# Earlier pair loads, an earlier first routing, and another opening order in a vision tower with a mixture of experts

## The edit

The tile for image pairs is made in the front and cleared there; the first two pairs are loaded at the end of the front, as soon as the tokens are stored, ahead of the barrier. Two tables say where the first groups go: first halves of groups 0 to 3 at steps 3, 5, 6 and 8 (before: 4, 6, 7, 9), second halves of groups 0 to 2 at steps 4, 6 and 8 (before: 6, 7, 9); all others stay. The store of the routed sums has a lag of 2 in place of 3. In the opening, ScalarE copies the row terms ahead of its second square in place of its fourth, GpSimd folds group 1 before it splits the position squares, and TensorE does the first convolution before the position squares.

```diff
+FIRST_HALF = {0: 3, 1: 5, 2: 6, 3: 8}
+SECOND_HALF = {0: 4, 1: 6, 2: 8}
+
+def step_of(g, lag, late):
+    if lag == 0:
+        return FIRST_HALF.get(g, place_of(g, late))
+    if lag == 1:
+        return SECOND_HALF.get(g, place_of(g + 1, late))
+    return place_of(g + lag, late)
...
+            elif isinstance(i, int):
+                for g in range(r_first, r_stop):
+                    if step_of(g, lag, late) == period * i + u:
+                        fn(g, g % 4, g // 4)
             elif third != 1:
-                g = 4 * i + (c - lag)
-                if not isinstance(g, int) or r_first <= g < r_stop:
-                    fn(g, (c - lag) % 4, i + (c - lag) // 4)
+                fn(4 * i + (c - lag), (c - lag) % 4, i + (c - lag) // 4)
...
+def load_pair(sp, h1d, h1s, h1_in, g, slot):
+    src = h1d[bass.ds(2 * g, 2), :, :].rearrange("b t d -> t b d")
+    sp.dma_start(h1s[:, slot, 0:4:2, :], src[0:HALF[0]]).then_inc(h1_in[slot], 16)
+    sp.dma_start(h1s[0:HALF[1], slot, 1:4:2, :], src[HALF[0]:T]).then_inc(h1_in[slot], 16)
...
             g.memset(c["mur"][:, :, :, :], 0.0).then_inc(s_zero, 1)
+            g.memset(c["h1s"][:, :, :, :], 0.0).then_inc(s_zero, 1)
...
-                if i == 3:
+                if i == 1:
                     a.wait_ge(s_gb, 1)
...
-                sp.wait_ge(yt_zero, 16 * GA)
                 sp.wait_ge(h1_out[0], 16 * (-(-GA // 2)))
                 sp.wait_ge(h1_out[1], 16 * (GA // 2))
+                for g in range(2):
+                    load_pair(sp, h1d, c["h1s"], c["h1_in"], g, g)
+                sp.wait_ge(yt_zero, 16 * GA)
...
                 fold(0, 0, 0)
                 split_rows(p)
+                fold(1, 1, 0)
                 split_squares(p)
-                fold(1, 1, 0)
...
                 mixed_values(pe)
+                conv_x(0, 0, 0)
                 position_squares(pe)
-                conv_x(0, 0, 0)
...
-            p.memset(h1s[:, :, :, :], 0.0).then_inc(n["s_h1"], 1)
...
-            load_h1(0, 0, 0)
-            load_h1(1, 1, 0)
...
-                ('r', 3, halves(store_h4))], 0, GR)
+                ('r', 2, halves(store_h4))], 0, GR)
```

More of the change, by code:

```diff
@@ L202, in build @@
         mur = sb("mur", [128, B, 2, 2])
+        h1s = sb("h1s", [128, 2, 4, D])
+        h1_in = [sem(f"h1_in{i}") for i in range(2)]
         front(nc, io, sb, bank, wide, dict(
             ident=ident, identb=identb, ones=ones, onesb=onesb, before=before, beforeb=beforeb,
-            eps_ln=eps_ln, tenth=tenth, wq=wq, fscale=fscale, mur=mur), h1d, gbd, ytk)
+            eps_ln=eps_ln, tenth=tenth, wq=wq, fscale=fscale, mur=mur, h1s=h1s, h1_in=h1_in), h1d, gbd, ytk)
         back(nc, io, sb, sem, bank, wide, dict(
             ident=ident, identb=identb, ones=ones, onesb=onesb, before=before, beforeb=beforeb,
-            wq=wq, fscale=fscale, mur=mur, eps_ln=eps_ln), h1d, h3d, h4d, xed, ytk, out)
+            wq=wq, fscale=fscale, mur=mur, eps_ln=eps_ln, h1s=h1s, h1_in=h1_in), h1d, h3d, h4d, xed, ytk, out)
+def load_pair(sp, h1d, h1s, h1_in, g, slot):
+    src = h1d[bass.ds(2 * g, 2), :, :].rearrange("b t d -> t b d")
+    sp.dma_start(h1s[:, slot, 0:4:2, :], src[0:HALF[0]]).then_inc(h1_in[slot], 16)
+    sp.dma_start(h1s[0:HALF[1], slot, 1:4:2, :], src[HALF[0]:T]).then_inc(h1_in[slot], 16)
 def front(nc, io, sb0, bank, wide, c, h1d, gbd, ytk):
@@ L576, in _ @@
                 store_squares(sp)
-                sp.wait_ge(s_zero, 2)
+                sp.wait_ge(s_zero, 3)
                 pipeline(sp, 0, GA, [(0, load_x), (0, load_gb), (2, clear), (7, store)], begin=2)
-                sp.wait_ge(yt_zero, 16 * GA)
                 sp.wait_ge(h1_out[0], 16 * (-(-GA // 2)))
                 sp.wait_ge(h1_out[1], 16 * (GA // 2))
+                for g in range(2):
+                    load_pair(sp, h1d, c["h1s"], c["h1_in"], g, g)
+                sp.wait_ge(yt_zero, 16 * GA)
             @block.gpsimd
@@ L879, in _ @@
                 v.wait_ge(s_mrT, 1)
-                v.wait_ge(s_zero, 2)
+                v.wait_ge(s_zero, 3)
                 mur = c["mur"]
@@ L967, in back @@
     uptob = sb("uptob", [128, 128], BF16)
-    h1s = sb_early("h1s", [128, 2, 4, D])
+    h1s, h1_in = c["h1s"], c["h1_in"]
     mrs = sb_early("mrs", [128, 2, 8])
@@ L1029, in back @@
     n = {}
-    for name in ("s_wt", "s_ws", "s_zr", "s_c", "upto_r", "s_c2", "s_h1",
+    for name in ("s_wt", "s_ws", "s_zr", "s_c", "upto_r", "s_c2",
                  "mrs_r", "xq_r", "q_r", "xqb_r", "qt_done", "xqT_r", "ffn_done", "h2_r", "bnc",
@@ L1040, in back @@
         n[name] = sem(name)
-    h1_in = [sem(f"h1_in{i}") for i in range(2)]
     h3_out = [sem(f"h3_out{i}") for i in range(2)]
@@ L1118, in load_h1 @@
                 after(sp, n["h2_r"], g - 1)
-                src = h1d[bass.ds(2 * g, 2), :, :].rearrange("b t d -> t b d")
-                sp.dma_start(h1s[:, slot, 0:4:2, :], src[0:HALF[0]]).then_inc(h1_in[slot], 16)
-                sp.dma_start(h1s[0:HALF[1], slot, 1:4:2, :], src[HALF[0]:T]).then_inc(h1_in[slot], 16)
+                load_pair(sp, h1d, h1s, h1_in, g, slot)
             def store_h3(g, slot, rnd):
@@ L1127, in store_h3 @@
                 sp.dma_start(dst[HALF[0]:T], h3[0:HALF[1], slot, 1:4:2, :]).then_inc(h3_out[slot], 16)
-            sp.wait_ge(n["s_h1"], 1)
             def load_h3(g, slot, rnd):
```

## What the kernel has to compute

```python
h = tokens(x)                       # 128 images, 10 shifted channels, norm, 8x8 patch conv: 169 tokens of 128
h = h + distance_attention(ln(h))   # softmax(scale / (|x - position| + 0.1)) over 256 positions
h = h + fp8_ffn(ln(h))              # one scale over all tokens: needs the largest |x|
h = h + softmax(ln(h) ln(h)^T * SCALE) ln(h)            # per image, 169 x 169
y = ln(h)
p, i = top_k(softmax(y @ router.T + bias), 6)           # 64 experts, 6 per token
h = h + shared_experts(y) / 2 + sum_k p_k * expert_{i_k}(y)   # capacity per expert, sums by token
```

## Where the time went without the edit

| what | before |
|---|---|
| time, median of 3 runs | 3404.18 us (3403.26 to 3407.26) |
| the profiled execution | 3409.52 us, its span 3407.7 us |
| busy TensorE / VectorE / ScalarE / GpSimd | 2485.6 / 2189.8 / 1659.2 / 2430.8 us |
| GpSimd's scatters, and its later spreads | 1014 and 1080 |
| first scatter starts | 681.55 us |
| last spread starts | 3369.37 us |

### One profiled run, no edit

How to read it: one execution, slowest core, us unless ns; L and a number is a source line. 1 busy time by engine, 2 the same in 40 slices (tenths; PEclk the granted TensorE clock), 3 DMA queues, 4 the chain that set the end, 5 groups by cost and what they waited for, 6 DMA issues and landing times. The chain is left out here.

```text
span 3407.7 us, 63255 instructions
## 1 busy us (share of the span) xinstructions
PE 2485.6 (73%) x14076; PEld 1881.6 (55%) x14077; DVE 2189.8 (64%) x7761; ACT 1659.2 (49%) x4362; POOL 2430.8 (71%) x2518
## 2 busy tenths in 40 slices
PE   5999995788777767667675377777777787777772
PEld 4877774454444434334443166666666676666761
DVE  6899997688876767767665344444444444677773
ACT  5988886556554545545553033333333333333331
POOL 4777772077777777777777777777777777777774
PEclk7999998566665667766666578888889878778785
DMA  7878773133332333323323254444444444799994
GB/s 293 274 267 271 261 265 107 35 98 104 104 105 92 102 96 101 101 91 101 98 93 95 74 132 127 127 126 113 111 112 112 113 112 113 240 305 304 306 285 166
DMA packets 401886, 522.41 MB, mean 153 GB/s; under 512 B 65596, under 2 KB 329490, under 8 KB 390514
## 3 DMA queue, kind: packets, MB, share of 16 engines
q1 hardware_dynamic: 318546, 373.60, 36.6%
q0 software_dynamic: 83232, 147.75, 12.5%
HBM read 257.02 MB, written 264.08 MB: 153 GB/s over the span
## 5 line engine op out<-in xcount | busy, mean ns | idle before, releaser
L1107 POOL DMA_INDIRECT ytk<-yo,idxy x1080 | 1051.9, 974 | 329.3 <-issue 326.3
L1098 POOL DMA_INDIRECT xed<-xr,idxs x1014 | 998.9, 985 | 392.0 <-issue 307.2
L1514 ACT ACTIVATE yo<-wide,gi 128x128 f32<-128x128 f32 x1080 | 307.8, 368 | 861.3 <-DMA ytk<-yo,idxy 827.8
L1863 DVE SCALAR_TENSOR_TENSOR ae<-the,bank 128x256 f32<-128x256 f32 x270 | 113.3, 420 | 606.2 <-ACT the L1505 605.5
L1367 PE MATMUL wide<-wdt,hT 64*128 x2160 | 373.6, 323 | 171.6 <-DVE hT L1872 168.7
L1349 PE MATMUL bank<-wgu,xeT 128*128 x2160 | 371.9, 326 | 155.3 <-ACT xeT L1499 152.9
L1349 PEld LDWEIGHTS bank<-wgu,xeT 128*128 128x128 f32 x2160 | 331.8, 234 | 197.7 <-issue 196.6
L1367 PEld LDWEIGHTS wide<-wdt,hT 64*128 64x128 f32 x2160 | 314.6, 221 | 222.8 <-issue 219.8
L1277 PE MATMUL wide<-xn,e 128*128 128x128 f32 (+3 forms) x1024 | 278.7, 396 | 1.6 <-ACT e L1436 1.6
L594 POOL TENSOR_TENSOR weff<-w,gam 128x384 f32<-128x384 f32 x338 | 268.6, 828 | 8.8 <-DMA tokb<-in_tokb 8.8
L1285 PE MATMUL wide<-ident,xr 128*128 128x128 f32 x169 | 44.6, 413 | 256.0 <-DVE xr L1607 256.0
(11 more groups left out here) (334 smaller groups left out, 5064.5 us busy)
## 6 DMA issues: line engine op xcount, KB each, us to landing
xin<-xed SPq DMA_DIRECT2D x1080, 74.0 KB
ytk<-zeros SPq DMA_DIRECT2D x42, 1536.0 KB, 9.7
yg<-ytk SPq DMA_DIRECT2D x42, 1536.0 KB
xs<-in_xcol SPq DMA_DIRECT2D x42, 1280.0 KB, 6.7
ytk<-yo,idxy POOLq DMA_INDIRECT x1080
xed<-xr,idxs POOLq DMA_INDIRECT x1014
H<-in_ximg SPq DMA_DIRECT2D x4, 2704.0 KB, 21.9
h1d<-H SPq DMA_DIRECT2D x42, 256.0 KB, 9.5
```

The costliest lines, as they stand in the source:

```text
L1098: p.indirect_dma_start(xed[:, :], bass.IndirectOffsetOnAxis(ap=idxs[:, slot, j, k:k + 1], axis=0), xr[:, slot, j, :], None).then_inc(scat[ ...
L1107: p.indirect_dma_start(ytk[:, :], bass.IndirectOffsetOnAxis(ap=idxy[:, slot, j:j + 1], axis=0), yo[:, slot % ES, j, :], None)\
L1514: last = a.activation(yo[:, slot % ES, j, :], eO[slot % 2][:, j * D:(j + 1) * D], ACT.Copy, scale=gi[:, slot, j, 0:1])
```

## Timing with the edit

Faster: a run takes 0.52% less time than it did.

The changed kernel took 3388.11 us, the median of 6 runs (3379.66 to 3390.93), against 3403.72 us before (3399.91 to 3411.4) beside it. The ratio is 0.9948, with an interval of 0.9937 to 0.9959: 14 to 21 us faster. The profiled execution took 3390.93 us, its span is 3389.1 us.

The account below looks back on a forecast made before the run. GpSimd was taken to bound the kernel from the first routed group on; opening 4 to 5 us, hand-over 5 and braid 21 less some 2 made about 28 to 29 us, hence 3376 us, range 3367 to 3388.

Parts of the forecast that it names:

- opening: Front, up to the first group's moments: convolution before position squares, earlier row-term split, second fold out of the way; 4 to 5 us.
- GpSimd bounds the kernel from the first scatter on: Routed token groups: indirect DMAs of 985 ns with 0.30 us issue between; GpSimd never runs dry after the first scatter.
- hand-over: After the barrier: ScalarE's first quantisation waits for the image pair; loading it before the barrier saves 5 us.
- Two steps fewer ahead of the first group's rows: Back, before the first scatter: two steps of 10.7 us without routing vanish, 21 us, less some 2 us.
- the sum: Path to the first scatter: all three expected savings together, about 28 to 29 us.
- The new table gives a group every two steps: Back, early groups: one routing and one plain step, about 31 us, match 24 scatters; a microsecond or two of waits.
- the way to the other side: Groups 1 to 3: rows come late, GpSimd waits 10.7 us before each, 32 us are given back, about 3407 us.
- braid: Back, attention steps with routing halves: group 0's halves move from steps 4 and 6 to 3 and 4; 21 us, less some 2.

## Review

### Why the prediction was right in its direction and too high in its gain

The kernel got faster by 15.6 us (3403.72 to 3388.11), where about 28 us were forecast; the time lies at the upper edge of the stated range. The main cause: the new step tables let GpSimd begin its scatters some 20 us sooner, the earlier load of the first image pairs adds 5.4 us, and about 8.4 us of that are given back, because GpSimd then runs dry before each of the next three groups, for 6.4 us before group 1 above all. GpSimd's stretch from first scatter to last spread grew from 2687.8 to 2696.2 us.

1. *GpSimd bounds the kernel from the first scatter on.* Right. A scatter takes 985 ns in both kernels with 0.30 us of issue between. In the three kernels without waits for rows (the one before, the changed one with empty tables, and the changed one with group 0's second half a step later) the stretch to the last spread was 2684 to 2688 us, whenever it began.

2. *The hand-over: with the image pair loaded ahead of the barrier, ScalarE needn't wait for it, 5 us.* Right: 5.4 us. Before, ScalarE's first quantisation started 5.43 us after the barrier, waiting for the image pair; now it starts with the barrier. With the tables emptied, so that opening and hand-over alone were left, the kernel took 3398.4 us against 3405.32, a gain of 6.9 us with an interval of 2 to 9 us.

3. *Two steps fewer ahead of the first group's rows, about 19 us.* Right: from the first quantisation to the first scatter it is 69.5 us in place of 89.5.

4. *The opening: with the first convolution ahead of the position squares and the row terms split earlier, the first group is finished 4 to 5 us sooner.* Not shown. TensorE turns the moments 3.8 us sooner, but the first group can't be finished without the row terms, which go out to memory and come back. They were split 9 us sooner, yet the loads that fetch them were issued at 52.48 us in place of 52.63, because issuing their six stores took 18.77 us in place of 9.85 and ended at 47.1 and 47.3 us. I followed the moments and left out the other thing that the same matmul waits for. The front ended 2.5 us sooner in this pair of traces, but with the old opening it ended at 586.6 us in one run and at 578.7 in another, the earliest of all, and with the new one at 580.9 to 584.1 in three. So the first scatter came 27.9 us sooner, as the sum had it, partly by luck: the 2.5 us of the front in it are less than that spread. What the opening is worth, or whether it is worth anything, stays open.

5. *"The new table gives a group every two steps, one with routing and one plain, also about 31 us", with a microsecond or two of waits.* This is the step that failed. It holds from group 1 on: there the rows come 31.7 and 32.5 us apart, and the waits are 1.3 and 1.7 us. It doesn't hold from group 0 to group 1. Step 4 has group 0's second half alone and step 5 group 1's first half alone, and a half alone costs a step almost as much as both together: 17.2 and 21.1 us, where a step with both lasts 20.9 and a plain one 10.7. Group 1's rows come 37.9 us behind group 0's, 24 scatters last 31.2, and GpSimd waits 6.4 us. I counted routing by groups; it has to be counted by the steps that carry any half. The kernel before would have told: its step with group 0's first half alone lasted 20.4 us. The prediction named late rows as the way to the other side, with 10.7 us of waiting before each of groups 1 to 3 and 32 us given back; that is what came, at about a quarter of the size.

That this is the cause, and not another part of the change, two runs show. With the tables and the earlier routed store put into the kernel before, and nothing else, the waits were the same, 9.0 us, and the kernel took 3393.7 us against 3405.32: 11.6 us are left of the 20 to 22 by which the scatters began sooner. And with group 0's second half moved one step back in the changed kernel, beside group 1's first half, the first scatter came 8.9 us later after the first quantisation, the two steps took 31.6 us in place of 38.3, the waits vanished, and the kernel took 3389.05 us, 16.3 us below the kernel before that ran beside it: the same gain within the intervals, with a first scatter 9 us later in the braid. Before, group 1's rows had been ready 20.3 us after group 0's, whose scatters last 31.2 us, so they had a lead of 11 us. Group 0's rows then came 27.9 us sooner and group 1's only 10.3; this used the lead up, and what went beyond it became waiting.

The predicted time was 12 us too low. About 7 us of it are the waits beyond those allowed for. The rest, about 5 us, isn't traced to one thing: the front ended 2.5 us sooner where 4 to 5 were booked for the opening, and what is left is less than the 11 us by which runs of one kernel lie apart.

### What to carry to other kernels

When a serial engine is fed in groups, its start date is only half of the sum: list, for each of the first groups, when its input comes and when the engine is ready for it, and take the latest of (input date + work still to do). Where the following inputs stay in their places, a start brought forward is worth at most the lead that they have. In this braid a step's cost depends mostly on whether it carries any half, and little on how many, so halves that share a step are cheaper than halves on two steps (31.6 us for two steps in place of 38.3).

When a value is made sooner, look for the other thing that its consumer waits for before the gain is booked.

### What was not expected of the hardware

Timeline of VectorE in the opening, one small instruction with two inputs from SBUF, before and in the kernel before with the tables put in, whose opening is the same:

```profile
59.01 6.99 DVE L797 SCALAR_TENSOR_TENSOR vr<-mv,rs 128x4 f32<-128x4 f32 x1
```
```profile
59.62 0.80 DVE L812 SCALAR_TENSOR_TENSOR vr<-mv,rs 128x4 f32<-128x4 f32 x1
```

Before, it took 6.99 us and ended at 66.00 us, 0.02 us after the last of GpSimd's 24 fold instructions in a row, which ran from 49.67 to 65.98 us; in the other run GpSimd also folded without a break past it (from 55.50 to 66.40 us), and it took 0.80 us. The Trainium skill, page "SBUF — State Buffer", section "Who interferes with whom", says that a VectorE instruction with two SBUF inputs contends with a GpSimd instruction that reads SBUF, and calls the port pair that they share an exclusive lock. The trace agrees as far as the end goes. A fold instruction takes 0.68 us here (5.47 us for 8), so the wait was about ten of them long in one run and about one in the other; why the two differ isn't shown.

What follows the long wait does show. TensorE's third convolution starts at 64.32 and 64.44 us in these two runs. But ScalarE gets the statistics that VectorE makes next only at 67.51 us in place of 62.57, and TensorE waits for ScalarE in turn. Timeline of TensorE behind the third convolution:

```profile
75.34 2.07 PE L652 MATMUL wide<-post,xT 128*128 128x256 f32 x4 [4.99 <-ACT xT L717]
```
```profile
71.83 1.13 PE L667 MATMUL wide<-post,xT 128*128 128x256 f32 x4 [1.75 <-ACT xT L732]
```

That is 3.5 us. The ten matmuls up to the fourth convolution then took 5.07 us at a granted clock of 0.50 of full speed, TensorE's level of 1.2 GHz, in place of 2.75 us at 1.00, its level of 2.4 GHz: 2.3 us more, and the fourth convolution starts at 80.41 us in place of 74.58. (In the changed kernel the same matmuls also ran at 0.50, behind a wait of only 1.76 us, so the length of this one wait doesn't settle the clock.) The first store of tokens is issued at 109.36 and 102.75 us, and the front ends at 586.64 and 578.72 us. So most of the 7.9 us between two runs with the same opening is there before the first tokens leave, and it begins with this one instruction of VectorE.

In the new opening TensorE's second convolution, 40 matmuls, took 7.17 us after the wait of 5.43 us, at a mean granted clock of 0.64, between the two levels; with the old opening, after a wait of 1.91 us and a first convolution just before it, the same matmuls took 4.70 us at 1.00. Views of the windows (window, us, busy us of PE, PEld, DVE, ACT, POOL with counts, granted clock, DMA share, GB/s), changed kernel and the kernel before with the tables:

```profile
54.50:62.00 7.50, 7.50 (x42) 7.07 (x41) 3.89 (x14) 1.37 (x3) 5.47 (x8) 0.64 0.74 218
```
```profile
55.30:60.00 4.70, 4.67 (x41) 4.54 (x40) 2.94 (x13) 1.37 (x3) 4.50 (x7) 1.00 0.61 183
```

So with the first convolution moved ahead, TensorE stood nearly idle before the row terms came, and the convolution behind the gap took 2.5 us longer. It is no chance of one run: in the three other runs with the first convolution ahead it took 6.1 to 6.5 us, and in both runs with the old opening 4.70.
